# Moving the set-up of the expert weights behind the token mixing in an audio tower kernel on eight cores

## The chip, the cores and the metric

The kernel runs on the 8 cores of one Trainium2 chip; each core works on its own eighth of the batch. The metric is the device time of one execution in microseconds, that of the slowest core, and the median of the runs is given. Before the change it is 230.34 us (three runs, 229.8 to 230.54).

## The reference, cut to what matters

The input x is 64 x 256 x 64 (batch, length, channels). Three stages follow each other:

```python
# token mixing: nine-wide windows, additive attention in each
key = einsum(x_win, W_key); qry = einsum(x_ctr, W_qry)
score = einsum(tanh(qry[:, :, None, :] + key + b), v)
h = einsum(x_win, softmax(score, axis=2))
# attention with 8 heads of 64 channels on the normed rows
h = h + attention(layernorm(h), WQ, WK, WV, Wout, bout)
# 8 experts with 256 hidden units, the best two of each token by a gate
h = h + experts(layernorm(h), Wg, bg, W1, b1, W2, b2)
```

After the windows 248 tokens are left in each sequence. All arithmetic is float32 in the reference.

## The kernel before, in words

Each core has 8 sequences, worked on as four pairs (p = 0 to 3). The five engines each run a fixed, hand-written order of steps, and semaphores join them. A step that an engine waits for holds up everything behind it in that engine's order; VectorE is called DVE in the profile, GpSimd POOL, ScalarE ACT, TensorE PE, SyncE SP.

**Token mixing of a pair.** TensorE makes keys and queries (`kq`), ScalarE copies them to SBUF (line 517). GpSimd adds every query to the nine keys of its window, 18 additions less one in `query_plus_key` (lines 371 to 390), into the tile `tanh`; for pair 0 VectorE does two thirds of it (`first_sums`). The tile has one buffer, so the sums of pair p wait until TensorE has made the window scores of pair p - 1 (`until_filled(pool, "sc", p - 1)`, line 374) and until ScalarE has copied `kq` of pair p. ScalarE then takes the tanh (line 532, `window_tanh`), TensorE makes the scores (line 1092, 72 matmuls), VectorE and ScalarE the softmax over nine (`softmax_shift`, `window_exp`, `softmax_norm`; its lines 799 to 808 turn the exponents into weights `sn` and split off two low parts), and TensorE and VectorE make the weighted sum of the rows and the centred rows `hn`.

**Attention of a pair.** ScalarE squares the rows, VectorE makes the inverse root with small steps on four numbers per partition (`normal_rows`, lines 713 to 727: lines 715 to 721 are the small ones, line 723 scales the rows into `nn`). TensorE transposes `nn` (line 959), ScalarE and VectorE split it in a high part (`nst_high`, line 468) and a low part (line 683), and TensorE makes the grams (line 1006). ScalarE copies them into `g` (line 508), VectorE makes their low parts (line 698), TensorE the row maxima's products (line 1020), VectorE the maxima (line 782), and after a small DMA TensorE the scores (line 994), ScalarE the exponents (line 419), TensorE the sums with the values (line 1057). `keep_warm` (line 921) puts products of zeros into TensorE's waits. The banks of PSUM are handed from step to step in TensorE's order; so `score(1, 4)` waits until VectorE has read the row maxima `mx7` of pair 1 out of its banks.

**Experts of a pair.** `layer1` (line 983) and `gate` (line 1033) multiply the normed rows, in two parts, with `w1` and `g_w`. `w1` on its upper 64 partitions holds the shifted weights' high parts and on its lower 64 their low parts. They are set up once, from two tiles that four DMAs fill (`experts_in` and `last_in`; both lie in `hid`, which holds the hidden units from the experts of pair 0 on):

1. GpSimd subtracts `last_in` from `experts_in`, 128 x 2056 numbers (`set_up_experts` of GpSimd, line 358), after a wait for the four DMAs.
2. ScalarE copies the result into `g_w` and `w1`, rounded to the type of the matmul (`set_up_experts` of ScalarE, lines 557 and 558), after a wait for step 1.
3. GpSimd subtracts, for the lower partitions, the rounded weights from the exact ones (`set_up_experts_low`, lines 365 and 367), after a wait for step 2. TensorE's first `layer1` and `gate` wait for this (`experts_ready`).

Before the change step 1 stands between the sums of pair 1 and pair 2 in GpSimd's order, step 3 between those of pair 2 and pair 3, and step 2 in ScalarE's order ahead of the copies of pair 0's grams (line 568). GpSimd has no other work until the sums of the experts' rows, from about 125 us on.

Of the kernel before, what the change touches and what calls it, by code (L numbers as in the profile page):

```python
# [117 lines left out]
def audio_tower(nc, io):  # L118
    ctx = ExitStack()
    with ctx:  # L120
# [210 lines left out]
        @block.gpsimd  # L331
        def _(pool):
            steps, summed = [0], [0]
            for t in (kq[:, :, LENGTH:264], sn[:, :, :, :], wt[:, :], mx[:, :, :, :]):
                nc.gpsimd.memset(t, 0.0)
            nc.gpsimd.memset(rden[:, :], 0.0).then_inc(zeroed, 1)

            def link(ins):

                steps[0] += 1  # L340
                ins.then_inc(y_summed, 1)
                pool.wait_ge(y_summed, steps[0])

            def expert_sum(p, ep):

                until_drained(pool, "yn", EP * p + ep)
                link(nc.gpsimd.tensor_tensor(yw[:, ep, :, 0, :], yw[:, ep, :, 0, :], yw[:, ep, :, 1, :], ALU.add))  # L347
                if ep == 0:
                    hold(pool, drained["h2n"], p + 1)
                total = h2[:, p % 3] if ep == 0 else res[:, p]  # L350
                nc.gpsimd.tensor_tensor(res[:, p], total, yw[:, ep, :, 0, :], ALU.add).then_inc(experts_summed, 1)
                pool.wait_ge(experts_summed, EP * p + ep + 1)

            def set_up_experts():


                pool.wait_ge(experts_loaded, 64)
                nc.gpsimd.tensor_tensor(experts_in, experts_in, last_in, ALU.subtract).then_inc(experts_shifted, 1)  # L358

            def set_up_experts_low():  # L360

                hold(pool, t_summed, summed[0])
                pool.wait_ge(split_high["experts"], 1)
                low = slice(C, 2 * C)
                nc.gpsimd.tensor_tensor(g_w[low, :], experts_in[low, EXPERTS * HID:], g_w[low, :], ALU.subtract)
                w1_low = w1[low, :, :, :].rearrange("p e c n -> p (e c n)")
                nc.gpsimd.tensor_tensor(w1_low, experts_in[low, 0:EXPERTS * HID], w1_low, ALU.subtract
                                        ).then_inc(experts_ready, 1)
                pool.wait_ge(experts_ready, 1)

            def query_plus_key(p):


                until_filled(pool, "sc", p - 1)
                until_drained(pool, "kq", p)
                rows = PADDED // WIN
                q = kq[:, 1, WIN // 2:WIN // 2 + PADDED].rearrange("p (a e) -> p a e", e=WIN)
                k = kq[:, 0, 0:PADDED + WIN].rearrange("p (a e) -> p a e", e=WIN)

                for r in range(0 if p else PART * (PARTS - 1), WIN):  # L380
                    t = tanh[:, r, :].rearrange("p (a e) -> p a e", e=WIN)
                    last = nc.gpsimd.tensor_tensor(t[:, :, 0:r + 1], q[:, :, 0:r + 1],  # L382
                                                   k[:, 0:rows, r:r + 1].broadcast_to([128, rows, r + 1]),
                                                   ALU.add)
                    if r < WIN - 1:
                        last = nc.gpsimd.tensor_tensor(t[:, :, r + 1:WIN], q[:, :, r + 1:WIN],  # L386
                                                       k[:, 1:rows + 1, r:r + 1].broadcast_to([128, rows, WIN - 1 - r]),
                                                       ALU.add)
                last.then_inc(t_summed, 1)
                summed[0] += 1  # L390

            query_plus_key(0); query_plus_key(1); set_up_experts(); query_plus_key(2); set_up_experts_low()
            query_plus_key(3); expert_sum(0, 0); expert_sum(0, 1); expert_sum(0, 2); expert_sum(0, 3)
            expert_sum(1, 0); expert_sum(1, 1); expert_sum(1, 2); expert_sum(1, 3); expert_sum(2, 0)
            expert_sum(2, 1); expert_sum(2, 2); expert_sum(2, 3)

        @block.scalar
        def _(act):
# [32 lines left out]
            def score_rows(p):  # L431

                until_filled(act, "scn", p - 1)
                act.wait_ge(filled["sc"], p + 1)
                nc.scalar.activation(sc[:, :], bank_of("sc", p)[:, 0:QUARTER], ACT.Copy).then_inc(drained["sc"], 1)
# [15 lines left out]
            def window_exp(p):  # L451

                until_drained(act, "scn", p)
                nc.scalar.activation(sexp[:, :, :], sexp[:, :, :], ACT.Exp).then_inc(s_exped, 1)
# [7 lines left out]
            def norm1_cols(p):  # L462

                if p >= 2:
                    until_filled(act, latest(p - 2, *[f"g{i}" for i in range(2)], *[f"s{i}" for i in range(8)],
                                             *[f"mx{i}" for i in range(8)]), p - 2)
                act.wait_ge(filled["nst"], p + 1)
                nc.scalar.activation(nst[0][:, p % 2].rearrange("p b half (t r) -> p (b half) t r", t=2),
                                     banks_of("nst", p)[:, :, 0:256].rearrange("p t (q r) -> p q t r", r=64), ACT.Copy
                                     ).then_inc(split_high["nst"], 1)  # L470
# [29 lines left out]
            def gram_out(p, i, par):  # L500


                if p >= 2:
                    until_filled(act, latest(p - 2, *[f"s{n}" for n in range(8) if n // 2 % 2 == i],
                                             *[f"mx{n}" for n in range(4 * i, 4 * i + 4)]), p - 2)
                until_filled(act, f"g{i}", p)
                rows = slice(C * par, C * par + C)
                nc.scalar.activation(g[rows, p % 2, 4 * i + par:4 * i + par + 3:2, :],  # L508
                                     banks_of(f"g{i}", p)[rows, :, 0:PAIR], ACT.Copy).then_inc(split_high[f"g{i}"], 1)

            def keys_queries(p):

                hold(act, t_summed, p)
                if p == 1:
                    hold(act, first_summed, PARTS - 1)
                act.wait_ge(filled["kq"], p + 1)
                nc.scalar.activation(kq[:, :, 0:LENGTH], bank_of("kq", p).rearrange("p (k l) -> p k l", k=2), ACT.Copy
                                     ).then_inc(drained["kq"], 1)

            def window_tanh(p, part=None):  # L520

                if part is None:
                    rows = slice(0, WIN)
                    act.wait_ge(t_summed, p + 1)
                else:
                    rows = slice(PART * part, PART * part + PART)
                    if part < PARTS - 1:
                        act.wait_ge(first_summed, part + 1)
                    else:
                        act.wait_ge(t_summed, 1)  # L530
                of = tanh[:, rows, :].rearrange("p r w -> p (r w)")
                nc.scalar.activation(of, of, ACT.Tanh, bias=tok[:, 1:2]).then_inc(tanh_done, 1)  # L532
# [21 lines left out]
            def set_up_experts():  # L554

                act.wait_ge(experts_shifted, 1)
                nc.scalar.activation(g_w[:, :], experts_in[:, EXPERTS * HID:], ACT.Copy)
                nc.scalar.activation(w1[:, :, :, :].rearrange("p e c n -> p (e c n)"), experts_in[:, 0:EXPERTS * HID],
                                     ACT.Copy).then_inc(split_high["experts"], 1)
# [5 lines left out]
            act.wait_ge(tok_loaded, 16)  # L565
            keys_queries(0); window_tanh(0, 0); set_up_maps(); window_tanh(0, 1); window_tanh(0, 2); keys_queries(1)
            score_rows(0); window_exp(0); set_up_products(); window_weights(0); window_out(0); squares1(0)
            window_tanh(1); keys_queries(2); score_rows(1); norm1_cols(0); window_exp(1); set_up_experts()
            gram_out(0, 1, 0); gram_out(0, 0, 0); gram_out(0, 0, 1); gram_out(0, 1, 1); keys_queries(3)
            window_tanh(2); window_weights(1); score_rows(2); maxima(0, 0); window_out(1); squares1(1)  # L570
            scores_exp(0, 0); scores_exp(0, 1); window_exp(2); scores_exp(0, 5); window_tanh(3); maxima(0, 1)
            norm1_cols(1); window_weights(2); attn_sums(0, 0); scores_exp(0, 4); score_rows(3); gram_out(1, 0, 0)
            gram_out(1, 0, 1); gram_out(1, 1, 0); gram_out(1, 1, 1); scores_exp(0, 2); attn_sums(0, 2)
            scores_exp(0, 6); scores_exp(0, 7); window_exp(3); attn_sums(0, 3); scores_exp(0, 3); maxima(1, 0)
            window_out(2); attn_sums(0, 1); squares1(2); scores_exp(1, 4); scores_exp(1, 0); scores_exp(1, 5)
            window_weights(3); scores_exp(1, 1); norm1_cols(2); attn_sums(1, 2); maxima(1, 1); attn_sums(1, 0)
            gram_out(2, 0, 0); gram_out(2, 0, 1); scores_exp(1, 2); gram_out(2, 1, 0); scores_exp(1, 6)
# [745 lines left out]
```

## Time and profile before

| | |
|---|---|
| median of three runs | 230.34 us |
| range of the runs | 229.8 to 230.54 us |
| span of the profiled execution, slowest core (core 4) | 228.0 us |
| spans of the eight cores | 226.5 to 228.0 us |
| busy: TensorE, VectorE, ScalarE, GpSimd | 208.3, 152.8, 127.2, 52.5 us |

The span goes from the first to the last instruction of a core in one profiled execution; the profile gives no device time of its own for that execution, so the 2.3 us between its span and the median of the runs stand for what lies around the span. A row of a timeline names its start and its duration in us, the engine, the line of the kernel, the operation, what it writes and reads, the shape, how many instructions were merged (xN, and then the duration is that of the whole group), and in brackets the engine's idle time ahead of it with what ended it. TensorE's busy share counts matmuls up to modelled ends, so rows of it overlap by a little.

### The profile page before, as it was taken

To read this page: it belongs to the slowest core of one execution; us is meant where nothing else is said; L and a number is where in the kernel's file an instruction comes from. 1 tells how busy PE (TensorE), PEld (TensorE's weight loads), DVE (VectorE), ACT (ScalarE), POOL (GpSimd) and SP (SyncE) were. 2 spreads that over 40 slices of the span, in tenths; PEclk is the share of its full clock that TensorE was granted. 3 is DMA by queue.
4 is the path that set the end of the run, shared out by engine and by line. 5 is a ranking of instruction groups with operands and counts; after the bars stand their busy time and mean duration, and the time that the engine had idled before them with its cause. 6 is when DMAs were issued, how large, how long until landed. Compare 5 with 4: busy or idle time off the path is not lost.

```text
span 228.0 us, 3750 instructions; the slowest of 8 cores (226.5 to 228.0 us)
## 1 busy us (share of the span) xinstructions
PE 208.3 (91%) x1470; PEld 125.8 (55%) x1470; DVE 152.8 (67%) x293; ACT 127.2 (56%) x176; POOL 52.5 (23%) x92
## 2 busy tenths in 40 slices
PE   5698847699999999999999999999999999999980
PEld 2574523465655646758556457845548285468430
DVE  4746496888599879996975965685224646563463
ACT  2342628518974758747744958646526476349620
POOL 2419099991000000000000200043007200019000
PEclk9999997889999999999999999999999999999997
DMA  6989600000000000000000000001000100000101
GB/s 122 262 168 218 134 1 0 3 3 0 6 0 4 3 1 0 3 0 4 3 1 0 1 3 0 0 1 26 2 3 0 25 3 0 0 3 1 22 0 22
DMA packets 6697, 5.99 MB, mean 26 GB/s; under 512 B 5016, under 2 KB 6040, under 8 KB 6424
## 3 DMA queue, kind: packets, MB, share of 16 engines
q1 hardware_dynamic: 6392, 5.48, 11.2%
q10 hardware_dynamic: 288, 0.28, 0.4%
q8 instruction: 11, 0.18, 0.3%
q14 instruction: 6, 0.05, 0.1%
HBM read 5.12 MB, written 0.51 MB: 25 GB/s over the span
## 4 chain that ended last, share of the span: by engine, by line
PE 76%; POOL 8%; ACT 4%; issue 3%; DVE 3%; DMA 3%; SPq 0%; DVEq 0%; POOLq 0%
PE psum L983 13%; PE psum L1045 12%; PE psum L994 12%; PE psum L1057 10%; PE psum L1020 7%; PE psum L953 5%; POOL tanh L382 3%; PE psum L1081 3%; DMA prob<-in_maps 3%; POOL tanh L386 3%; PE psum L1006 3%; POOL hid L358 2%; ACT tanh L532 2%; PE psum L1175 2%; PE psum L1155 2%
## 5 line engine op out<-in xcount | busy, mean ns | idle before, releaser
L782 DVE TENSOR_REDUCE mx<-psum 128x4 f32<-128x992 f32 x32 | 36.9, 1185 | 11.5 <-PE psum L1020 11.4
L347 POOL TENSOR_TENSOR tanh<-tanh 124x256 f32<-124x256 f32 x12 | 8.9, 738 | 139.7 <-DVE tanh L758 139.2
L419 ACT ACTIVATE prob<-psum 124x992 f32<-124x992 f32 x32 | 30.9, 997 | 10.3 <-PE psum L994 10.1
L403 ACT ACTIVATE hid<-psum 128x992 f32<-128x992 f32 x32 | 30.4, 1000 | 9.9 <-PE psum L983 9.8
L1057 PE MATMUL psum<-prob,nn 124*64 124x496 f32 x128 | 29.7, 589 | 0.0
L1045 PE MATMUL psum<-hid,w 128*64 128x496 f32 x128 | 29.1, 586 | 0.0
L994 PE MATMUL psum<-g,nst_high 128*124 128x496 f32 x64 | 26.6, 416 | 0.0
L983 PE MATMUL psum<-n2st_high,w 128*128 128x496 f32 x64 | 26.1, 408 | 0.0
L983 PE MATMUL psum<-n2st_low,w 128*128 128x496 f32 x64 | 24.8, 387 | 0.0
L994 PE MATMUL psum<-g,nst_low 128*124 128x496 f32 x64 | 24.8, 387 | 0.0
L412 ACT ACTIVATE yt<-psum,biases 128x496 f32<-128x496 f32 x16 | 10.8, 675 | 20.2 <-PE psum L1045 20.2
L698 DVE TENSOR_TENSOR g<-psum,g 64x992 fp32r<-64x992 f32 x16 | 18.8, 1187 | 2.9 <-ACT g L508 2.7
L1020 PE MATMUL psum<-nst_high,g 128*128 128x248 bf16 x128 | 19.1, 286 | 1.5 <-DVE g L698 1.5
L427 ACT ACTIVATE ut<-psum 128x496 f32<-128x496 f32 x16 | 9.3, 584 | 15.3 <-PE psum L1057 15.2
L1020 PEld LDWEIGHTS psum<-nst_high,g 128*128 128x128 bf16 x128 | 11.3, 102 | 11.2 <-issue 5.1
L382 POOL TENSOR_TENSOR tanh<-kq 128x196 f32<-128x196 f32 (+8 forms) x30 | 14.6, 488 | 11.7 <-PE psum L1092 6.4
L508 ACT ACTIVATE g<-psum 64x992 fp32r<-64x992 f32 x16 | 15.6, 989 | 1.8 <-PE psum L1006 1.6
L746 DVE TENSOR_TENSOR utn<-psum,ut 128x992 f32<-128x992 f32 x8 | 9.4, 1190 | 10.4 <-PE psum L1175 10.4
L1045 PEld LDWEIGHTS psum<-hid,w 128*64 128x64 f32 x128 | 8.3, 136 | 13.3 <-issue 12.8
L758 DVE TENSOR_TENSOR tanh<-psum,comb 124x512 f32<-124x512 f32 x16 | 10.6, 686 | 7.0 <-PE psum L953 6.8
L1057 PEld LDWEIGHTS psum<-prob,nn 124*64 124x64 f32 x128 | 7.9, 136 | 13.1 <-issue 11.8
L983 PEld LDWEIGHTS psum<-n2st_high,w 128*128 128x128 f32 x64 | 12.0, 188 | 5.2 <-DVE n2st_low L683 1.6
(135 smaller groups left out, 330.5 us busy)
## 6 DMA issues: line engine op xcount, KB each, us to landing
hid<-in_experts SPq DMA_DIRECT2D x2, 514.0 KB, 10.9
hid<-in_last SPq DMA_DIRECT2D x2, 514.0 KB, 12.7
const<-in_const SPq DMA_DIRECT2D x1, 556.0 KB, 9.0
xin<-in_x SPq DMA_DIRECT2D x1, 512.0 KB, 10.9
w<-in_W2T SPq DMA_DIRECT2D x1, 512.0 KB, 6.8
out<-xt SPq DMA_DIRECT2D x8, 62.0 KB
prob<-in_maps SPq DMA_DIRECT2D x1, 384.0 KB, 6.3
xt<-in_xT SPq DMA_DIRECT2D x1, 384.0 KB, 7.7
```

The lines of the kernel that those rows point to most:

```text
L382: last = nc.gpsimd.tensor_tensor(t[:, :, 0:r + 1], q[:, :, 0:r + 1], k[:, 0:rows, r:r + 1].broadcast_to([128, rows, r + 1]), ALU.add)
L403: nc.scalar.activation(hid[:, e, :, :], banks_of(f"l1_{e}", p)[:, :, 0:PAIR], ACT.Relu).then_inc(drained[f"l1_{e}"], 1)
L419: nc.scalar.activation(prob[0:HALF, prob_slot(p, i), :].rearrange("p (k n) -> p k n", k=2), banks_of(f"s{i}", p)[0:HALF, :, 0:PAIR], ACT.E ...
L508: nc.scalar.activation(g[rows, p % 2, 4 * i + par:4 * i + par + 3:2, :], banks_of(f"g{i}", p)[rows, :, 0:PAIR], ACT.Copy).then_inc(split_h ...
L698: last = V.tensor_tensor(g[others, p % 2, heads, :], banks_of(f"g{i}", p)[rows, :, 0:PAIR], g[rows, p % 2, heads, :], ALU.subtract)
L782: V.tensor_reduce(to[:, :, :, b], banks_of(f"mx{i}", p)[:, :, 0:PAIR].rearrange("p r (k s) -> p r k s", k=2), AX.X, ALU.max).then_inc(drai ...
L953: return nc.tensor.transpose(out, of, ident[0:rows, 0:rows])
L983: last = mm(banks_of(f"l1_{e}", p)[:, c, 0:PAIR], w1[:, e, c, :], tokens(n2st[n][:, p % 2]), start=(n == 0), stop=(n == 1))
L994: last = mm(banks_of(f"s{i}", p)[0:HALF, par, 0:PAIR], nst[n][:, p % 2, b, tt, 0:HALF], g[:, p % 2, 4 * four + par:4 * four + par + 3:2, b ...
L1020: last = mm(banks_of(f"mx{i}", p)[:, k // 2, TOKENS * (k % 2):TOKENS * (k % 2) + TOKENS], hi_half(g[:, p % 2, 4 * four + k, at:at + 128]), ...
L1045: last = mm(bank_of(f"l2_{ep}", p)[64 * par:64 * par + 64, 0:PAIR], w2[:, 2 * e + c, :], hid[:, e, c, :], start=(c == 0), stop=(c == 1))
L1057: last = mm(bank_of(f"av{i}", p)[64 * par:64 * par + 64, 0:PAIR], nn[0:HALF, p % 2, 2 * tt + b, 0:C], prob[0:HALF, prob_slot(p, 2 * i + tt ...
```

## The change

The order of three steps changes; no instruction is added or taken away. GpSimd's two subtractions go behind the sums of all four pairs, and ScalarE's copy goes from a place ahead of pair 0's gram copies to one ahead of the exponent of pair 3 (`window_exp(3)`).

```diff
@@ GpSimd
-            query_plus_key(0); query_plus_key(1); set_up_experts(); query_plus_key(2); set_up_experts_low()
-            query_plus_key(3); expert_sum(0, 0); expert_sum(0, 1); expert_sum(0, 2); expert_sum(0, 3)
+            query_plus_key(0); query_plus_key(1); query_plus_key(2); query_plus_key(3); set_up_experts()
+            set_up_experts_low(); expert_sum(0, 0); expert_sum(0, 1); expert_sum(0, 2); expert_sum(0, 3)
@@ ScalarE
-            window_tanh(1); keys_queries(2); score_rows(1); norm1_cols(0); window_exp(1); set_up_experts()
-            gram_out(0, 1, 0); gram_out(0, 0, 0); gram_out(0, 0, 1); gram_out(0, 1, 1); keys_queries(3)
+            window_tanh(1); keys_queries(2); score_rows(1); norm1_cols(0); window_exp(1); gram_out(0, 1, 0); gram_out(0, 0, 0); gram_out(0, 0, 1); gram_out(0, 1, 1); keys_queries(3)
...
-            scores_exp(0, 6); scores_exp(0, 7); window_exp(3); attn_sums(0, 3); scores_exp(0, 3); maxima(1, 0)
+            scores_exp(0, 6); scores_exp(0, 7); set_up_experts(); window_exp(3); attn_sums(0, 3); scores_exp(0, 3); maxima(1, 0)
```

## Rows read from the trace of the kernel before

**Rows 1.** The page: chain that ended last, by engine.

```profile
PE 76%; POOL 8%; ACT 4%; issue 3%; DVE 3%; DMA 3%; SPq 0%; DVEq 0%; POOLq 0%
```

**Rows 2.** Cores: span, mean granted clock.

```profile
core 1: 226.5 us, clock 0.979
```

**Rows 3.** TensorE of core 1 in order of time: start, duration (us), instruction.

```profile
40.72 2.12 PE L1092 MATMUL psum<-tanh,tok 128*32 128x63 f32 x72 [1.75 <-ACT tanh L532]
...
57.00 0.49 PE L1006 MATMUL psum<-nst_high,a_w 128*128 128x496 f32 x1
```

**Rows 4.** GpSimd of core 4 in order of time.

```profile
16.07 0.29 POOL L382 TENSOR_TENSOR tanh<-kq 128x28 f32<-128x28 f32 x1 [6.44 <-PE psum L1092]
...
28.69 4.57 POOL L358 TENSOR_TENSOR hid<-hid 128x2056 f32<-128x2056 f32 x1 [5.46 <-DMA hid<-in_last]
...
39.76 0.65 POOL L382 TENSOR_TENSOR tanh<-kq 128x252 f32<-128x252 f32 x1
...
40.64 4.54 POOL L367 TENSOR_TENSOR w<-hid,w 64x2048 fp32r<-64x2048 f32 x1
...
51.79 0.65 POOL L382 TENSOR_TENSOR tanh<-kq 128x252 f32<-128x252 f32 x1
```

**Rows 5.** VectorE of core 4 in order of time.

```profile
29.68 3.67 DVE L802 TENSOR_TENSOR sn<-sexp,srec 63x72 f32<-63x72 f32 x1
...
36.21 4.59 DVE L698 TENSOR_TENSOR g<-psum,g 64x992 fp32r<-64x992 f32 x4 [2.05 <-ACT g L508]
...
53.23 0.14 DVE L715 TENSOR_TENSOR stat<-stat 124x4 f32<-124x4 f32 x1
...
54.59 0.68 DVE L723 TENSOR_TENSOR nn<-psum,stat 124x504 f32<-124x504 f32 x1
...
55.92 0.49 DVE L808 TENSOR_TENSOR sn<-sn 63x72 f32<-63x72 f32 x2
...
71.64 0.23 DVE L802 TENSOR_TENSOR sn<-sexp,srec 63x72 f32<-63x72 f32 x1
...
72.31 3.37 DVE L782 TENSOR_REDUCE mx<-psum 128x4 f32<-128x992 f32 x3
```

**Rows 6.** VectorE of core 0 in order of time.

```profile
28.88 4.80 DVE L808 TENSOR_TENSOR sn<-sn 63x72 f32<-63x72 f32 x2
```

**Rows 7.** TensorE of core 4 in order of time.

```profile
14.75 1.20 PE L1092 MATMUL psum<-tanh,tok 128*32 128x63 f32 x72
...
26.25 1.20 PE L1092 MATMUL psum<-tanh,tok 128*32 128x63 f32 x72 [0.76 <-ACT tanh L532]
...
29.34 0.49 PE L1006 MATMUL psum<-nst_high,a_w 128*128 128x496 f32 x1 [0.54 <-DVE nst_low L683]
...
43.25 1.38 PE L1092 MATMUL psum<-tanh,tok 128*32 128x63 f32 x72 [1.76 <-ACT tanh L532]
...
56.99 0.38 PE L1108 MATMUL psum<-const,sn 63*96 63x63 f32 x4
...
58.57 0.50 PE L1006 MATMUL psum<-nst_high,a_w 128*128 128x496 f32 x1
...
75.16 0.48 PE L994 MATMUL psum<-g,nst_high 128*124 128x496 f32 x1
```

**Rows 8.** Core 4 by stretch: busy us of PE, PEld, DVE, ACT, POOL; clock.

```profile
34.00:35.00 1.00, 0.78 (x5) 0.58 (x6) 0.16 (x1) 1.00 (x1) 1.00 (x4) 0.50 0.00 0
...
37.00:38.00 1.00, 1.00 (x6) 0.32 (x3) 1.00 (x2) 0.97 (x3) 1.00 (x3) 0.85 0.00 0
```

**Rows 9.** ScalarE of core 4 in order of time.

```profile
33.41 1.90 ACT L558 ACTIVATE w<-hid 128x2048 fp32r<-128x2048 f32 x1
35.21 3.76 ACT L508 ACTIVATE g<-psum 64x992 fp32r<-64x992 f32 x4
...
67.00 0.25 ACT L454 ACTIVATE sexp<-sexp 63x72 f32<-63x72 f32 x1
69.28 0.58 ACT L427 ACTIVATE ut<-psum 128x496 f32<-128x496 f32 x1 [2.03 <-PE psum L1057]
```

## The prediction, made before the changed kernel ran

> **What bounds the kernel now.** I read the page's chain first: three quarters of it are TensorE, but 8% are GpSimd and 4% ScalarE [rows 1]. So the second view is the engines in order of time, to see where TensorE hangs on those two. From the grams of pair 1 (line 1006, 58.57 on core 4) TensorE has dense work; before them GpSimd's queue decides: the expert subtraction of line 358 (28.69 to 33.26), the sums of pair 2 right behind it (to 39.76 + 0.65 = 40.41), ScalarE's tanh of them, and at 43.25 TensorE's window scores of pair 2, with idle time that the tanh ended [rows 4, 7]. What an earlier gram is worth the cores say: on core 1 it starts at 57.00, 1.57 us ahead of core 4, and its span is 226.5 against 228.0, 1.5 us less [rows 2, 3, 7]. I therefore count the change at that gram, and then ask what is added behind it.
>
> VectorE's timeline shows a second thing. Line 802, 63x72 elements, lasts 3.67 us from 29.68, until GpSimd's subtraction ends (33.26), and 0.23 at 71.64 with GpSimd idle. On core 0 it is the line after it, 808, that is caught: two instructions in 4.80 us, against 0.49 for the same two at 55.92 [rows 4 to 6]. Both have two operands in SBUF. The grams' low parts (line 698) have one in PSUM: their four took 4.59 us from 36.21, beside GpSimd's sums, 1.15 each, with no such stretch [rows 4, 5]. The change moves GpSimd's two long operations, so what they hold up moves too.
>
> **What goes away.** In the code the sums of pair 2 need the window scores of pair 1 and ScalarE's keys and queries. The scores end at 26.25 + 1.20 = 27.45; in the first turn GpSimd started 0.12 after their end (14.75 + 1.20 = 15.95 to 16.07) [rows 4, 7]. So the sums start at 27.57 and, with the 7.15 of before (33.26 to 40.41), end at 34.72. ScalarE's copies of the grams (line 508) no longer stand behind its set-up: the first gram, four matmuls from 29.34, is there by 30.5, and with 3.76 for the four they end at 34.3, before the sums [rows 7, 9]. From the end of the sums to the scores of pair 2 it was 43.25 - 40.41 = 2.84, so these start at 37.56. TensorE is free for them: VectorE's four low parts run from 31.5 to 36.1 (4.59), the third lets three row maxima go from 35.0 to about 36.8. At the full clock the scores end at 38.76, and the sums of pair 3, which stand right behind them now, run from 38.88 to 46.03, where they ended at 51.79 + 0.65 = 52.44 [rows 4, 7]: **6.4 us earlier**.
>
> **What is added, first term: the high subtraction beside norm1(1).** It follows at 46.08 and ends at 50.65 (4.57). VectorE began the products of norm1(1) (line 715, four elements per partition, both operands in SBUF) at 53.23, 8.6 us after the scores of pair 2 (43.25 + 1.38 = 44.63) [rows 5, 7]; a faster TensorE makes it 7.5 at the least. So it gets there at 46.3 to 47.4, just behind GpSimd, which starts at 38.76 + 7.3. No row has so small a step beside a long GpSimd operation: its cost lies between 0 and the 4.4 us that are left of the operation. The nearest rows are lines 802 and 808, held to its end with operands in SBUF too [rows 5, 6], so I take it as held. The Trainium skill's page "SBUF — State Buffer", section "SBUF: two separate sides", says that a VectorE operation with two SBUF inputs and a GpSimd operation exclude each other for a whole instruction, whoever starts first. That goes by the operands, not by their size, so it gives the gain of 3.05 below; if the size decided it would be that of rival (a).
>
> Then line 715 starts at 50.70. By the distances of before the softmax weights of pair 2, which VectorE makes behind norm1(1), are ready 3.18 later (55.92 + 0.49 - 53.23), and nn itself 2.04 later, at 52.74. The weights' transposes, the scores of pair 3 and the grams of pair 1 follow on TensorE: 0.06 for the handover (an estimate), and the 1.58 that lay between the start of the transposes at 56.99 and the grams at 58.57. The grams start at 50.70 + 3.18 + 1.64 = 55.52 instead of 58.57 [rows 5, 7]: **a gain of 3.05 us**. The lock has eaten half of the 6.4.
>
> **Second term: TensorE's clock.** TensorE came to the weights' transposes at 56.99 without idle time, some 0.3 us behind those of nn, so to nn 13.4 us behind the start of pair 2's scores [rows 7]; now that is 51.0, or up to a good 1 us sooner with a full clock. It then waits for nn until 52.74, 1.6 to 3 us, and 0.7 us more for the weights. Before, it stood idle for 3 us in front of 34.2, and the granted clock, 1.00 until then, was 0.50 in the stretch from 34 and 0.85 in that from 37: a good 3 us at the lower level, after an idle time of 3 us [rows 8]. Core 1 ran pair 2's scores in 2.12 instead of 1.20 us [rows 3, 7]. If the clock stays, the term is 0; if it falls as it did there, part of the fall lies in the waits, and the scores of pair 3 and some matmuls of the grams cost 0.5 to 1; if it lasts twice as long, 1.8. I take 0.9.
>
> **Third term: ScalarE's copy.** It now stands ahead of the softmax exponent of pair 3, which ran at 67.00. It costs 1.9 (35.21 - 33.41 = 1.80 to the next start, and 0.1 for the gate's weights). Behind it ScalarE was idle for 2.03 us before 69.28, waiting for TensorE [rows 9]. So it is hidden but for some 0.05; without that cover it would be 1.9.
>
> **Fourth term: the low subtraction beside softmax_norm(3).** It waits for that copy; in the times of before it would run from 69.2 to 73.8 (4.54). VectorE reaches line 802 of pair 3 at 71.64, is held to 73.85 and comes to its three row maxima 2.2 us late, at 74.5 instead of 72.31. They take 1.12 each (3.37 for three), and the second frees the banks of score(1, 4), which so starts at 74.5 + 2.25 + 0.05 = 76.8 and not at 75.16 [rows 4, 5, 7]. **Cost 1.65 us** on TensorE, and the other 0.55 is slack. Bounds: 0 if line 802 comes later than the operation, 2.2 if all of it shows. After that nothing waits: the weights' first reader is line 983, behind the whole attention of pair 0, and the inputs in `hid` are overwritten only behind it by relu. The experts' DMAs stay where they are in SyncE's queue, and GpSimd issues none.
>
> **The sum**, against the profiled execution: -3.05 + 0.9 + 0.05 + 1.65 = -0.45 us on its span of 228.0, so 227.55. Around the span lie 230.34 - 228.0 = 2.3 us by the median of the runs, which I leave alone: **229.9**. With the bounds (clock 0 to 1.8, second lock 0 to 2.2, 0.3 for the cores' different starts) the forecast's own range is 228.3 to 231.2.
>
> **The rivals.** (a) *The small steps of norm1(1) run beside the subtraction.* Then only line 802 behind them is held until 50.65 and the weights are ready 0.75 later, at 51.4 instead of 53.9. The grams come 2.5 us sooner still and TensorE has no long wait: -5.55 + 1.65 = -3.9, **226.4**. For it: no row shows so small an operation held. Against: the same kind of operands. Chance 0.10. (b) *The second lock misses*, as VectorE comes to line 802 after GpSimd's end: -3.05 + 0.95 = -2.1, **228.2**. It needs VectorE 2.2 us later against ScalarE, and both follow TensorE there. Chance 0.13. (c) *Slower: the lower clock reaches into the dense work.* After the waits from 51 to 54 TensorE goes on at half clock through scores, grams and row maxima. Each us of it costs 0.5; it decides from 4.2 us of dense work (2.1 us, and -3.05 + 1.65 + 2.1 = +0.7), and 6 us of it with all of the second lock's 2.2 give -3.05 + 3.0 + 2.2 = +2.15. Priced in between, +1.4: **231.7**. For it: the fall seen after 3 us of waiting. Against: the work in front of this wait is denser than that of before. Chance 0.17. (d) *Nothing comes through*, since TensorE with its dense work from 58 us on sets the end by itself: **230.3**. Against: core 1's span. Chance 0.10. The forecast has 0.50.
>
> **How the numbers follow.** A measurement of this kernel can tell 0.3%, 0.7 us, from no change. Of the forecast's 0.50, centred 0.45 below no change, 0.22 are faster by more, 0.22 within and 0.06 slower; (a) and (b) add 0.23 faster, (c) 0.15 slower and 0.02 within, (d) 0.10 within: faster 0.45, same 0.34, slower 0.21. The range leaves out (a) with 0.10 and the top of (c) with 0.08: 227.8 to 231.6.
>
> **What the profile of the changed kernel would show.** On GpSimd the sums of pair 2 begin 0.1 us behind pair 1's scores (27.6), with no wait for the last DMA ahead of them, and the subtraction runs from about 46 to 50.7. On VectorE one row of the lines 715 to 721 lasts 3 to 4.4 us and ends with it; if all last 0.2 us and line 802 is the long one, it is (a). The grams of pair 1 start at 55.5 with a full clock, at 56 to 57 and more with slices of 0.50 ahead of them. A row of line 802 or 808 of about 2.4 us ends with the low subtraction, and score(1, 4) waits for VectorE; if not, it is (b). ScalarE has next to no idle time behind its copy. The prediction would be wrong if VectorE were through norm1(1) before GpSimd starts, if the two engines didn't exclude each other there, or if a third operation of VectorE, which I have not named, met one of the two.

## The result, and the profile after

The changed kernel takes **232.41 us** (median of 4, 231.78 to 233.73) against 230.44 of the kernel before it: the ratio is 1.0102, with a 95% interval of 1.0065 to 1.014. It is 2.0 us slower, where 0.5 us faster was forecast. In a later run of both (e10 below) it is 232.43 against 230.05, ratio 1.0103 (1.0076 to 1.0131). A ratio is one of means and not of the medians beside it, and it leaves out three executions in a slower state, in which cores of one die took longer at a lower granted clock (244.46 us in e6, 246.39 and 235.38 in the kernel before).

In the changed file one line of code is gone at line 568, so every line from there on has a number one lower: VectorE's line 708 is now 707, TensorE's 1006 is 1005. Each wait that an experiment adds for GpSimd shifts the lines behind it by one again.

The page of the kernel after, its span and its chain by engine; beside [rows 1] GpSimd has lost 5 points of the chain and VectorE has gained 10:

```profile
span 230.2 us, 3751 instructions; the slowest of 8 cores (226.0 to 230.2 us)
...
PE 75%; DVE 13%; POOL 3%; ACT 3%; DMA 3%; issue 1%; SPq 0%; DVEq 0%
```

Two of the eight cores, span and mean granted clock; core 0 is the slowest now, core 2 was granted more:

```profile
core 0: 230.2 us, clock 0.973
...
core 2: 226.6 us, clock 0.986
```

**GpSimd** in order of time, core 0 (start, duration, instruction). The third turn of sums starts 0.10 us behind pair 1's scores (25.81 + 1.20 on this core), the fourth ends at 46.55, and the two subtractions lie where they were forecast to lie, within 0.7 us (compare [rows 4]):

```profile
27.11 0.29 POOL L382 TENSOR_TENSOR tanh<-kq 128x28 f32<-128x28 f32 x1 [4.32 <-PE psum L1091]
...
39.36 0.29 POOL L382 TENSOR_TENSOR tanh<-kq 128x28 f32<-128x28 f32 x1 [5.07 <-PE psum L1091]
...
45.91 0.64 POOL L382 TENSOR_TENSOR tanh<-kq 128x252 f32<-128x252 f32 x1
46.50 4.55 POOL L358 TENSOR_TENSOR hid<-hid 128x2056 f32<-128x2056 f32 x1
...
69.90 4.57 POOL L367 TENSOR_TENSOR w<-hid,w 64x2048 fp32r<-64x2048 f32 x1
```

**VectorE**, core 0 (compare [rows 5]). The row to see is the first: line 707, four elements, lasts 4.41 us and ends with GpSimd's high subtraction (46.50 + 4.55 = 51.05). Line 791, the end of softmax_shift(2), and line 714, the first product of norm1(1), come behind it. The second hold is line 801, 2.32 us, and it puts the three row maxima at 75.00:

```profile
46.67 4.41 DVE L707 TENSOR_SCALAR stat<-stat 124x4 int32<-124x4 int32 x1
...
51.25 0.22 DVE L791 TENSOR_TENSOR sexp<-psum,smax 63x72 f32<-63x72 f32 x1
51.40 0.14 DVE L714 TENSOR_TENSOR stat<-stat 124x4 f32<-124x4 f32 x1
...
72.23 2.32 DVE L801 TENSOR_TENSOR sn<-sexp,srec 63x72 f32<-63x72 f32 x1
...
75.00 3.37 DVE L781 TENSOR_REDUCE mx<-psum 128x4 f32<-128x992 f32 x3
```

**TensorE**, core 0 (compare [rows 7]). It stands still for 3.77 us ahead of its transposes of the maxima at 51.52, released by line 791; then the first attention sums of pair 0 take 3.58 us instead of 1.88. All eight cores stand still there, for 3.75 to 3.81 us. The first row is another fall of the clock, which only this core of the eight has: its scores of pair 2 take 2.12 us instead of 1.20.

```profile
37.14 2.12 PE L1091 MATMUL psum<-tanh,tok 128*32 128x63 f32 x72 [0.73 <-ACT tanh L532]
...
51.52 0.61 PE L952 MATMUL psum<-const,mx 128*32 128x128 f32 x2 [3.77 <-DVE sexp L791]
...
53.72 3.58 PE L1056 MATMUL psum<-prob,nn 124*64 124x496 f32 x8
...
59.19 0.49 PE L1005 MATMUL psum<-nst_high,a_w 128*128 128x496 f32 x1
```

The same engine a little later: score(1, 4) waits 1.35 us for VectorE, where it followed the rows at 74.70 within 0.46 us before ([rows 7] has it at 75.16):

```profile
77.32 0.49 PE L993 MATMUL psum<-g,nst_high 128*124 128x496 f32 x1 [1.35 <-DVE mx L781]
```

**Granted clock** in stretches of core 0, the last number but two of each row. It falls inside the idle time (47.8 to 51.5) and stays at 0.50 in the dense work behind it until past 57. That is the lower of the two levels, 1.2 GHz, as in [rows 8].

```profile
46.00:48.00 2.00, 1.75 (x8) 1.10 (x6) 1.97 (x3) 1.89 (x2) 2.00 (x2) 1.00 0.00 0
50.00:52.00 2.00, 0.47 (x3) 0.41 (x4) 1.86 (x7) 0.50 (x2) 1.06 (x1) 0.65 0.00 0
52.00:54.00 2.00, 2.00 (x7) 1.19 (x8) 1.79 (x8) 2.00 (x2) 0.00 (x0) 0.50 0.00 0
...
56.00:58.00 2.00, 2.00 (x21) 0.70 (x21) 0.00 (x0) 0.19 (x1) 0.00 (x0) 0.64 0.02 4
```

On cores 2, 3 and 7 this fall lasts about half as long; core 2 is back at the full clock before 54 (0.50 from 50 to 53):

```profile
52.00:54.00 2.00, 2.00 (x17) 0.69 (x14) 0.00 (x0) 0.34 (x2) 0.00 (x0) 0.71 0.02 4
54.00:56.00 2.00, 1.94 (x81) 1.61 (x78) 0.69 (x1) 1.95 (x4) 0.00 (x0) 1.00 0.03 8
```

**ScalarE**, core 0 (compare [rows 9]): its copy of 1.90 us now ends at 69.59, and there is no idle time left ahead of 69.87. It was hidden, as forecast (e5 below shows that it adds nothing to the path):

```profile
67.69 1.90 ACT L558 ACTIVATE w<-hid 128x2048 fp32r<-128x2048 f32 x1
...
69.87 0.58 ACT L427 ACTIVATE ut<-psum 128x496 f32<-128x496 f32 x1
```

To compare kernels core by core I use three distances, each from rows of TensorE's timeline of every core: **D1** from the end of pair 1's window scores to the first gram of pair 1, **D2** from there to the first matmul of layer1, **D3** from there to the core's end. D3 is 127.0 to 127.3 us in every core of every kernel here: whatever the change does is done by then. What lies ahead of D1 holds the loading of x and differs by some 3 us between the cores of one execution.

| kernel | time, us (before beside it) | D1, eight cores | D2 |
|---|---|---|---|
| before | 230.4 | 30.0 to 33.4 | 42.3 |
| changed | 232.4 (230.4) | 30.0 to 32.2 | 43.9 |
| e1 shift first | 231.6 (230.6) | 28.9 to 30.0 | 44.1 to 45.3 |
| e2 variance early | 233.7 (230.6) | 28.2 to 33.6 | 43.9 to 45.3 |
| e3 warm in the hold, bank 0 | 237.0 (230.6) | 35.6 to 36.8 | 43.9 |
| e4 high late | 225.6 (230.6) | 24.6 | 43.9 |
| e5 low late | 230.7 (230.6) | 30.2 to 32.2 | 42.3 |
| e6 both late | 224.2 (230.6) | 24.6 to 25.6 | 42.3 |
| e7 warm in the hold, bank 2 | 230.0 (230.6) | 28.5 to 28.6 | 43.9 |
| e8 high behind the shift | 232.0 (230.6) | 28.8 to 30.5 | 44.2 to 45.3 |
| e9 shift first, warm | 229.4 (230.1) | 28.0, one 28.9 | 43.9 |
| e10 changed again | 232.4 (230.1) | 30.2 to 32.2 | 43.9 |

So the first hold is seen in D1 and the second in D2: +1.6 us, the same on all cores. Before, D1 holds falls of the clock too. On four of the eight cores the scores of pair 2 took 2.12 us, and on two more 1.93 and 1.96; in the changed kernel one core of eight has that.

### The profile page after: what moved, and what is told of

The parts are those of the page before. It is cut to its first block, busy times and chain, and to the rows that moved or that the text cites. A ratio compares the mean times of both kernels' runs of the same rounds, so it can differ in the third digit from the quotient of the medians.

```text
span 230.2 us, 3751 instructions; the slowest of 8 cores (226.0 to 230.2 us)
## 1 busy us (share of the span) xinstructions
PE 209.8 (91%) x1470; PEld 126.6 (55%) x1470; DVE 155.7 (68%) x293; ACT 127.3 (55%) x176; POOL 52.5 (23%) x92
## 4 chain that ended last, share of the span: by engine, by line
PE 75%; DVE 13%; POOL 3%; ACT 3%; DMA 3%; issue 1%; SPq 0%; DVEq 0%
PE psum L982 13%; PE psum L1044 12%; PE psum L993 12%; PE psum L1056 10%; DVE mx L781 5%; PE psum L952 5%; PE psum L1019 4%; PE psum L1080 3%; PE psum L1005 3%; DMA prob<-in_maps 3%; DVE stat L707 2%; PE psum L1091 2%; ACT tanh L532 2%; PE psum L1174 2%; PE psum L1154 2%; POOL tanh L382 2%
## 5 line engine op out<-in xcount | busy, mean ns | idle before, releaser
L781 DVE TENSOR_REDUCE mx<-psum 128x4 f32<-128x992 f32 x32 | 36.8, 1185 | 10.9 <-PE psum L1019 10.7
L1056 PE MATMUL psum<-prob,nn 124*64 124x496 f32 x128 | 31.3, 618 | 0.0
L1044 PE MATMUL psum<-hid,w 128*64 128x496 f32 x128 | 29.1, 586 | 0.0
L993 PE MATMUL psum<-g,nst_high 128*124 128x496 f32 x64 | 27.2, 424 | 1.4 <-DVE mx L781 1.4
L1019 PE MATMUL psum<-nst_high,g 128*128 128x248 bf16 x128 | 18.3, 277 | 1.2 <-DVE g L697 1.1
L993 PEld LDWEIGHTS psum<-g,nst_high 128*124 128x124 f32 x64 | 12.1, 188 | 6.7 <-DVE mx L781 1.5
```

What stands on the lines that cost most here:

```text
L781: V.tensor_reduce(to[:, :, :, b], banks_of(f"mx{i}", p)[:, :, 0:PAIR].rearrange("p r (k s) -> p r k s", k=2), AX.X, ALU.max).then_inc(drai ...
L993: last = mm(banks_of(f"s{i}", p)[0:HALF, par, 0:PAIR], nst[n][:, p % 2, b, tt, 0:HALF], g[:, p % 2, 4 * four + par:4 * four + par + 3:2, b ...
L1019: last = mm(banks_of(f"mx{i}", p)[:, k // 2, TOKENS * (k % 2):TOKENS * (k % 2) + TOKENS], hi_half(g[:, p % 2, 4 * four + k, at:at + 128]), ...
L1044: last = mm(bank_of(f"l2_{ep}", p)[64 * par:64 * par + 64, 0:PAIR], w2[:, 2 * e + c, :], hid[:, e, c, :], start=(c == 0), stop=(c == 1))
L1056: last = mm(bank_of(f"av{i}", p)[64 * par:64 * par + 64, 0:PAIR], nn[0:HALF, p % 2, 2 * tt + b, 0:C], prob[0:HALF, prob_slot(p, 2 * i + tt ...
```

## The experiments

Theory: two steps of VectorE are held beside GpSimd's two long subtractions. The first hold stops TensorE as well, because a step that frees its bank is queued behind, and the idle time brings the clock down for the dense work after it. Each experiment changes one link. All start from the changed kernel.

**e1, softmax_shift(2) ahead of variance1(1) on VectorE.**

```diff
-            row_max(0, 5); row_max(0, 7); row_max(0, 6); variance1(1); softmax_shift(2); norm1(1); softmax_norm(2)
+            row_max(0, 5); row_max(0, 7); row_max(0, 6); softmax_shift(2); variance1(1); norm1(1); softmax_norm(2)
```

> The changed kernel with one swap on VectorE: softmax_shift(2) ahead of variance1(1). Theory A (TensorE stands still beside the high subtraction because VectorE's line 707, a step with one operand in SBUF, is held for 4.4 us and softmax_shift(2), which frees the bank of TensorE's maxima(0, 1), is queued behind it): the shift runs before the hold, TensorE makes the maxima, score(0, 4) and the first attention sums, 2.8 us of work, inside the hold, the grams of pair 1 come 2.5 to 4.5 us earlier and the time is 228.5 to 230. Line 707 itself is still held for 3.5 to 4.4 us. Theory B (TensorE waits for something else there, such as a DMA or ScalarE): within 0.5 us of the changed kernel, 232.4.

Measured: 231.58 us, ratio to before 1.0051 (1.0033 to 1.007), 0.8 us below the changed kernel. Both theories missed the time: A gave 228.5 to 230 with grams 2.5 us and more sooner (by the median of the cores D1 is 2.0 us shorter), B 232.4. VectorE of core 1 (its slowest): the shift ends ahead of the hold, and line 707 is still held, 4.04 us:

```profile
45.98 0.22 DVE L791 TENSOR_TENSOR sexp<-psum,smax 63x72 f32<-63x72 f32 x1
...
46.57 4.04 DVE L707 TENSOR_SCALAR stat<-stat 124x4 int32<-124x4 int32 x1
```

TensorE of the same core: the attention sums run inside the hold at the full clock, 1.88 us, but then it waits 2.65 us for nn, and now it is the window scores of pair 3 that run at half clock, 2.12 us instead of 1.20:

```profile
48.31 1.88 PE L1056 MATMUL psum<-prob,nn 124*64 124x496 f32 x8
52.85 0.46 PE L958 MATMUL psum<-const,nn 64*128 64x64 f32 x8 [2.65 <-DVE nn L722]
...
54.48 2.12 PE L1091 MATMUL psum<-tanh,tok 128*32 128x63 f32 x72
```

So the bank was the reason for the standstill, and theory B falls. But the idle time has only moved, and with it the fall of the clock: the scores of pair 3 take 2.12 us on all eight cores, D1 is 29.1 on most, and D2, which includes work at half clock now, has grown to 44.1 to 44.5 on three cores and to 45.1 to 45.3 on the other five, where the low level lasted longer.

**e2, variance1(1) ahead of VectorE's last row maximum.**

```diff
-            row_max(0, 5); row_max(0, 7); row_max(0, 6); variance1(1); softmax_shift(2); norm1(1); softmax_norm(2)
+            row_max(0, 5); row_max(0, 7); variance1(1); row_max(0, 6); softmax_shift(2); norm1(1); softmax_norm(2)
```

> The changed kernel with variance1(1) ahead of VectorE's last row maximum of pair 0 (row_max(0, 6)), so that line 707 is done before GpSimd's high subtraction starts. The next steps beside it are softmax_shift(2), which reads PSUM, and then norm1(1), whose steps have four elements and two operands in SBUF. If steps of that size are held too, one of the lines 714 to 720 lasts about 3.5 us, TensorE works in the meantime and the time is that of the swap, 228.5 to 230. If they are not held (rival (a) of the prediction), nn is ready at about 49.5, only line 801 is held to the end of the subtraction, the grams come 2 us sooner still and the time is 226.5 to 228.

Measured: 233.71 us, ratio 1.0152 (1.0121 to 1.0182). It came out worse than both expectations, since on five cores line 707 did not get done. On core 0 it began at 46.09, 0.9 us ahead of the subtraction (46.97 to 51.51), beside the last short additions of GpSimd's sums, and ended at 51.53, with the row maximum queued behind it:

```profile
46.09 5.44 DVE L707 TENSOR_SCALAR stat<-stat 124x4 int32<-124x4 int32 x1
```

On core 3 it took 0.41 and was done; there line 714, a product of four elements with itself, was held for 3.74 us, to the end of the subtraction (45.41 + 4.60 on that core):

```profile
44.48 0.41 DVE L707 TENSOR_SCALAR stat<-stat 124x4 int32<-124x4 int32 x1
...
46.29 3.74 DVE L714 TENSOR_TENSOR stat<-stat 124x4 f32<-124x4 f32 x1
```

On the five cores with the long row, line 707 was held 5.44 to 5.50 us, longer than the subtraction itself (4.5 us). As I read it, short additions that follow each other can keep a step of VectorE out as well, until the long one takes over; no run isolates that. That the step's size is no protection is shown by line 714.

**e3, products of zeros in TensorE's standstill, in bank 0.**

```diff
-    ("s1", 0, 4), ("s5", 0, 6), ("mt1", 0, 1), ("s4", 0, 2), ("av0", 0, 4), ("nst", 1, 6), ("et", 2, 0),
+    ("s1", 0, 4), ("s5", 0, 6), ("warm", 9, 0), ("mt1", 0, 1), ("s4", 0, 2), ("av0", 0, 4), ("nst", 1, 6), ("et", 2, 0),
...
-            score(0, 5); maxima(0, 1); score(0, 4); attend_sum(0, 0); norm1_cols(1); window_weights(2)
+            score(0, 5); keep_warm(9, 16); maxima(0, 1); score(0, 4); attend_sum(0, 0); norm1_cols(1); window_weights(2)
```

> The changed kernel with 16 products of zeros (3.6 us at the full clock) in TensorE's order between score(0, 5) and maxima(0, 1), where it stands still beside the high subtraction. If the fall of the granted clock behind that idle time costs what the cores' rows say (5.7 us for work of 2.9), the clock stays at 1.00 from 50 to 58, the grams of pair 1 come 2 to 3 us earlier on the cores that had the fall, and the time is 229.5 to 230.5. If the clock does not matter, or falls in spite of the products, it is 232.4 or up to 0.5 more.

Measured: 236.99 us, ratio 1.0296 (1.026 to 1.0331), outside all that was expected. This tells nothing of the clock. The bank was badly chosen: bank 0 held the rows of pair 1 that norm1(1) reads, so the products waited for nn and then stood in the path themselves (TensorE, core 2). e7 has them in another bank:

```profile
54.63 5.57 PE L920 MATMUL psum<-rden 128*128 128x496 bf16 x16 [5.62 <-DVE nn L722]
```

**e4, the high subtraction behind softmax_norm(2).**

```diff
+                pool.wait_ge(s_normed, 3)
                 pool.wait_ge(experts_loaded, 64)
```

> The changed kernel with a wait of GpSimd for softmax_norm(2) ahead of the high subtraction, so that norm1(1) and softmax_norm(2) are done before it starts; the low one is as in the changed kernel. If the first hold is what took back the earlier sums, the grams of pair 1 start 4.5 to 6 us earlier than in the changed kernel, near 52 to 53 us, the second hold still costs 1.6 us, and the time is 226 to 227.5. If the dense work of TensorE from 58 us on sets the end by itself, it is 230.4 as before.

Measured: **225.58 us**, ratio 0.9815 (0.977 to 0.9861), 0.4 below the expected 226 to 227.5. GpSimd's high subtraction of core 7 and then TensorE of the same core: with VectorE free, the maxima, the attention sums and the grams of pair 1 follow without a standstill, and the grams start 24.6 us behind pair 1's scores on all eight cores:

```profile
49.24 4.62 POOL L359 TENSOR_TENSOR hid<-hid 128x2056 f32<-128x2056 f32 x1 [3.87 <-DVE sn L808]
```

```profile
46.40 0.38 PE L953 MATMUL psum<-const,mx 128*32 128x128 f32 x2
...
47.62 1.88 PE L1057 MATMUL psum<-prob,nn 124*64 124x496 f32 x8
...
51.31 0.49 PE L1006 MATMUL psum<-nst_high,a_w 128*128 128x496 f32 x1
```

D1 falls by 5.4 to 7.6 us against the changed kernel, with the granted clock at 1.00 from 32 to 62 on all cores, and D2 keeps its 43.9. The earlier sums were worth all that GpSimd's timeline said, and TensorE's dense work does not take it back.

**e5, the low subtraction behind the first inverse of the denominators.**

```diff
                 pool.wait_ge(split_high["experts"], 1)
+                pool.wait_ge(den_inverted, 1)
```

> The changed kernel with one more wait of GpSimd ahead of the low subtraction, for the first inverse of the denominators (den_inverted), behind which VectorE has for about 12 us only steps with an operand in PSUM. The high subtraction is as in the changed kernel. If the second hold (line 801 of pair 3 held 2.3 us, score(1, 4) waiting 1.35 us) costs 1.6 us on the path, as the distance from the grams of pair 1 to the first product of layer1 says (43.9 us against 42.3 before), that distance is 42.3 again and the time is 230.6 to 231.1. If the 1.6 us are given back later, 232.4.

Measured: 230.72 us, ratio 1.0022 (1.0002 to 1.0042). D2 is 42.3 again on all cores, and line 802 (801 of the changed kernel) of pair 3 takes 0.23 us instead of 2.32 (VectorE, core 4):

```profile
71.60 0.23 DVE L802 TENSOR_TENSOR sn<-sexp,srec 63x72 f32<-63x72 f32 x1
```

The second hold costs 1.6 to 1.7 us, by D2 and by the time. ScalarE's copy is still in its new place here, so with D2 as before it costs nothing.

**e6, both waits.** The edits of e4 and e5 together.

> Both waits of GpSimd at once: the high subtraction behind softmax_norm(2), the low one behind the first inverse. No long operation of GpSimd stands beside a step of VectorE that it can hold. If the two holds are all that the change cost, this is 1.5 us below the kernel with the first wait alone (225.6): 223.5 to 224.5, with no row of VectorE's lines 707 or 801 above 0.5 us. If the low subtraction meets another step in its new place, 225.6 or more.

Measured: **224.21 us**, ratio **0.973** (0.9715 to 0.9745): faster than both kernels, 6.4 us below the one before. VectorE of core 6: the steps that were held, now lines 709 and 803, take 0.17 and 0.23:

```profile
46.96 0.17 DVE L709 TENSOR_SCALAR stat<-stat 124x4 int32<-124x4 int32 x1
...
65.86 0.23 DVE L803 TENSOR_TENSOR sn<-sexp,srec 63x72 f32<-63x72 f32 x1
```

GpSimd of core 6, the two subtractions in their new places:

```profile
50.70 4.63 POOL L359 TENSOR_TENSOR hid<-hid 128x2056 f32<-128x2056 f32 x1 [4.02 <-DVE sn L809]
...
76.83 4.56 POOL L369 TENSOR_TENSOR w<-hid,w 64x2048 fp32r<-64x2048 f32 x1
```

**e7, products of zeros in the standstill, in bank 2.** As e3, with `("warm", 9, 2)`.

> The products of zeros again (16, ahead of TensorE's maxima(0, 1)), now in bank 2, which ScalarE has read by then; in the bank used before they waited for nn and lengthened the path themselves. TensorE is busy through the hold. If the clock's fall behind it costs what the rows say (2.8 us where it falls), the granted clock stays at 1.00 from 50 to 58, the attention sums take 1.9 instead of 3.5 us, and the time is 229.5 to 230.8. If the clock does not matter, 232.4.

Measured: 230.01 us, ratio 0.9972 (0.9948 to 0.9997). TensorE, core 0: busy through the hold, then the attention sums in 1.88 us instead of 3.58; the granted clock is 1.00 from 44 to 60 on all cores:

```profile
46.13 3.52 PE L920 MATMUL psum<-rden 128*128 128x496 bf16 x16
50.06 0.39 PE L952 MATMUL psum<-const,mx 128*32 128x128 f32 x2 [0.41 <-DVE sexp L791]
...
51.28 1.88 PE L1056 MATMUL psum<-prob,nn 124*64 124x496 f32 x8
```

D1 is 28.5 to 28.6 on all cores instead of 30.0 to 32.2. The hold is as long as before, and only the clock's fall behind it is gone: that fall costs 2.4 us of the time between the two medians, and 2.6 with each taken against its own kernel before.

**e8, the high subtraction behind softmax_shift(2).**

```diff
+                until_drained(pool, "scn", 2)
                 pool.wait_ge(experts_loaded, 64)
```

> The changed kernel with a wait of GpSimd for softmax_shift(2) ahead of the high subtraction, so that line 707 is done before it and the small steps of norm1(1), four elements each with two operands in SBUF, are what stands beside it. TensorE has its bank and works in the meantime. If such steps are held, one of the lines 715 to 721 lasts 4 us or more and the time is near that of the swap on VectorE (231 to 232). If they are not (rival (a)), nn is ready 1.5 us after the start, one of the lines 802 to 808 is held instead, for about 2.5 us, the grams come 2 us sooner and the time is 227.5 to 229.

Measured: 232.01 us, ratio 1.0068 (1.0053 to 1.0082). On core 3 the subtraction runs from 47.59 to 52.17. VectorE got through line 715 (714 of the changed kernel), and line 716, again four elements with two operands in SBUF, was held from 47.61 to 52.19. On all eight cores it is that line, for 4.57 or 4.58 us:

```profile
47.43 0.15 DVE L715 TENSOR_TENSOR stat<-stat 124x4 f32<-124x4 f32 x1
47.61 4.58 DVE L716 TENSOR_TENSOR stat<-stat 124x4 f32<-124x4 f32 x1
```

Such steps are held like the large ones. Rival (a) of the prediction falls.

**e9, the course that the prediction described.** The swap of e1, and 12 products of zeros behind the first attention sums, in bank 6:

```diff
-            score(0, 5); maxima(0, 1); score(0, 4); attend_sum(0, 0); norm1_cols(1); window_weights(2)
+            score(0, 5); maxima(0, 1); score(0, 4); attend_sum(0, 0); keep_warm(9, 12); norm1_cols(1); window_weights(2)
```

> The swap on VectorE (softmax_shift(2) ahead of variance1(1)) and 12 products of zeros (2.7 us) behind TensorE's first attention sums, in bank 6, where it waits for nn beside the hold. This is the course that the prediction described, with the clock's term at 0: the hold still ends with GpSimd's operation, nothing of TensorE is queued behind it, and TensorE stays at the full clock. The grams of pair 1 should start 28.1 us behind the end of pair 1's window scores, the second hold costs 1.6 us, and the time is 228.6 to 229.4. If a third cause is hidden in the changed kernel, it stays above 230.

Measured: 229.38 us, ratio 0.9981 (0.9952 to 1.001), so no difference from before that the interval would show; the time lies at the upper end of what was expected. The 0.7 us between it and its own kernel before are half of the 1.35 that the prediction's terms give without the clock's, and where the rest went the runs do not settle: the slowest core of this profile is the one whose pair 2 scores ran at half clock. TensorE, core 5 (its slowest):

```profile
48.76 1.88 PE L1056 MATMUL psum<-prob,nn 124*64 124x496 f32 x8
50.58 2.68 PE L920 MATMUL psum<-rden 128*128 128x496 bf16 x12
53.26 0.46 PE L958 MATMUL psum<-const,nn 64*128 64x64 f32 x8
```

D1 is 27.96 to 28.04 on seven cores, and 28.90 on core 5, whose pair 2 scores ran at half clock (2.12 us instead of 1.20). The expected 28.1 is met, so with the bank and the clock of this stretch taken care of nothing further is hidden in D1.

**e10, the changed kernel again.** No edit.

> The changed kernel again, on the chip of the run beside it: 232.4 with 231.8 to 233.7, and cores whose granted clock fell near 50 us with grams of pair 1 one to two us later, against the end of pair 1's window scores, than those where it did not.

Measured: 232.43 us. The three groups of cores are there again: D1 30.2 on one, 31.0 to 31.4 on five, and 32.1 and 32.2 on the two whose scores of pair 2 ran at half clock as well. The expectation spoke of cores where the clock did not fall near 50; there was none, and what differs between the first two groups is how long it stayed low (0.50 from 50 to 53 on core 2, from 49 to 55 on core 1).

## Why the prediction was wrong

**What goes away: right.** Sums of pair 2 and 3 as forecast, and D1 without the holds (24.6) against 31.1 on core 4 before is 6.5 us, where 6.4 was forecast for the end of the sums. e6 gives all of it back, 6.4 us. (Core 4, from which the forecast's rows come, had run the scores of pair 2 in 1.38 us; most other cores had more to gain from a full clock there.)

**First term: its size right, the held step wrong.** The gain of 3.05 us meant D1 = 55.52 - 27.45 = 28.07, and e9, which has TensorE's course as described, measures 28.0. That it fits is in part luck, as a hold ends with GpSimd's operation whichever step it catches. A hold to the end of GpSimd's operation is shown (4.41 us), as is the guess that a step of four elements is not spared (e2, e8). But the instruction caught was not one of norm1(1): it was line 708 in variance1(1), a TENSOR_SCALAR with one operand in SBUF, ahead of softmax_shift(2). The prediction asked only which steps have two operands in SBUF. The Trainium skill's page "SBUF — State Buffer", section "SBUF: two separate sides", names two classes of VectorE operations, those with two SBUF inputs and those in a 2-port performance mode. The prediction weighed only the first. The Trainium skill's page "VectorE: DVE Perf Modes", section "The perf-mode tier table (the rule you actually need)", gives `tensor_scalar` with fp32 operands in SBUF such a faster mode and `tensor_reduce` none. The traces agree, though the row's type is int32, of the same width: 4.41 us for the TENSOR_SCALAR beside the subtraction and 0.21 for a TENSOR_REDUCE beside it. That TENSOR_REDUCE stands in the trace of the kernel before, VectorE of core 4, where the subtraction ran from 28.69 to 33.26, with a RECIPROCAL behind it, neither of them held:

```profile
29.21 0.21 DVE L799 TENSOR_REDUCE ssum<-sexp 63x8 f32<-63x72 f32 x1
29.45 0.19 DVE L800 RECIPROCAL srec<-ssum 63x8 f32<-63x8 f32 x1
```

**Second term: the step that failed.** "TensorE came to the weights' transposes ... now that is 51.0, or up to a good 1 us sooner", and 0.9 us for the clock. The prediction had TensorE finish pair 0's first attention inside the hold and wait idle only for nn. In the trace softmax_shift(2) was queued behind the held line, it frees bank 1 that TensorE's maxima(0, 1) needs, and TensorE stood still for 3.8 us with that attention still to do. The trace of before had the order at hand: on core 4 softmax_shift(2) ended at 53.31, and TensorE's maxima(0, 1) followed 0.35 us later, so the shift had no room to come 4 us late. VectorE and then TensorE of that trace:

```profile
53.08 0.23 DVE L792 TENSOR_TENSOR sexp<-psum,smax 63x72 f32<-63x72 f32 x1
...
53.66 0.38 PE L953 MATMUL psum<-const,mx 128*32 128x128 f32 x2
```

Two things follow:

- the 3.0 us of work came behind the hold, of which 0.55 us show (D1 of e7, 28.55, against e9, 28.0), as nn is late too;
- the work fell into the lower clock. On core 0, from 51.52 to 57.23 it took 5.7 us for the maxima, score(0, 4) and the attention sums, which take 3.0 in e7 (50.06 to 53.10). Against e7 D1 is longer by 1.6 us on three cores, by 2.6 to 2.9 on four and, with the other fall at pair 2's scores (0.92 us), by 3.6 on core 0, the slowest. The three are the cores on which the low level was short.

So the clock's term was mis-sized as well: 2.7 us on core 0, and 3.6 with the other fall, where 0.9 was taken and 1.8 was the upper bound. The prediction read the length of a fall from core 4 alone, "a good 3 us". In the same execution of the kernel before, core 4 had the shortest ones (34 to 37, and 44 to 47); core 0 was at 0.50 from 35 to 45, and the mean clock from 36 to 44 is 0.50 there and on cores 3 and 6, against 0.92 on core 4.

The metric takes the slowest of eight cores, so a fall of the clock that hits most cores counts almost in full. The sum, redone for core 0: 28.07 + 0.55 + 2.7 + 0.9 = 32.2, and 32.18 was measured; the prediction had 28.07 + 0.9 = 28.97. The difference of 3.2 us on that core, less the 0.44 by which its scores of pair 1 ended sooner than core 4's before (27.01 against 27.45) and 0.1 in D2, is what separates the span, 230.2, from the forecast 227.55.

**Third term: right**, below 0.1 us.

**Fourth term: right.** 1.6 us by D2 (43.9 against 42.3) and by e5, where 1.65 was forecast, with line 801 held 2.32 for 2.2 and score(1, 4) as the step that waits.

**The rivals.** (a) falls with e2 and e8, (b) with the row of line 801, (d) with e4 and e6. Rival (c), the lower clock in dense work at 231.7, is nearest: such a fall is what cost most. But it had the fall behind a wait for nn, in the scores of pair 3, the grams and the row maxima. It came behind the wait for the bank, in the attention sums of pair 0, which (c) too had as done, so (c) has the same step wrong. It stood at 0.17, since the work ahead of the wait was thought dense enough to keep the clock; the clock fell on all eight cores.

## What to carry to other kernels

When a long GpSimd operation is moved, list what VectorE runs beside it in the new place, of every kind with an operand in SBUF that could be held, tiny steps too, and what is queued behind the first of them, on VectorE and on whoever waits for a bank from it. Moving it off the path of its own queue gained 6.4 us here, and two waits in GpSimd's order, which put it beside steps that read PSUM, made the difference between 2 us slower and 6.4 us faster. An idle time of TensorE ahead of dense work (2.65 us in e1, 3.75 to 3.81 us in the changed kernel) has to be priced twice, once as idle and once as half clock behind it, and the length of such a fall has to be read on all eight cores and not on one.

## What the runs showed of the hardware that had not been expected

- A TENSOR_SCALAR of four int32 elements per partition with one SBUF operand was held for 4.41 us by a GpSimd TENSOR_TENSOR in SBUF (e5: 4.45); a RECIPROCAL of eight elements beside the subtraction of before took 0.19, the 0.20 of elsewhere.
- A VectorE step that came while GpSimd ran short additions back to back was not done until the long operation behind them had ended: 5.44 us in e2, 0.9 of them ahead of the long operation. On three other cores of that execution it took 0.17 to 0.41 us.
- The fall of the clock made the grams start later by 1.6 or 2.7 us depending on the core, in the same program and behind the same idle time of 3.8 us: the level was 0.50 for half as long on three of the cores. With TensorE kept busy by products of zeros D1 agreed on all eight cores within 0.1 us. In e7 the products end 0.4 us ahead of the release they wait beside, and so cost nothing.
